# Two attention layers: softmax weights transposed by TensorE instead of by DMA

## The edit

TensorE transposes the high and the low f16 part of a unit, five chunks of 128 columns each, into the unit's own two score banks, read there as f16. ScalarE copies the high part from PSUM to SBUF, VectorE the low part. The transposing DMAs and the counts of their semaphores go. On TensorE the high part is turned first in the unit's step, the low part in the middle of the projection, and the scores of unit u+2 are now made after the miscellaneous items of the step; they wait for both copies of unit u.

```diff
         ident = sb("ident", [P, P])
+        ident16 = sb("ident16", [P, P], F16)
 ...
-        s_turned = [[sem(f"prob_turned{i}{s}") for s in range(TURNS)] for i in range(2)]
+        s_turned = [sem("prob_high_turned"), sem("prob_low_turned")]
+        s_taken = [sem("turned_high_taken"), sem("turned_low_taken")]
 ...
+        def turned(u, i):
+
+            return scores[:, u % 2, i, :].bitcast(F16)[:, 0:UP]
 ...
-            def turn(layer, b, u):
-
-                n = unit(layer, b, u)
-                if not is_int(n, TURNS):
-                    sp.wait_ge(s_pv, n - TURNS)
-                sp.wait_ge(s_phigh, n)
-                sp.dma_start_transpose(probT[HI][u % TURNS][:], parts[HI][u % TURNS][:])\
-                  .then_inc(s_turned[HI][u % TURNS], 16)
-                sp.wait_ge(s_plow, n)
-                sp.dma_start_transpose(probT[LO][u % TURNS][:], parts[LO][u % TURNS][:])\
-                  .then_inc(s_turned[LO][u % TURNS], 16)
 ...
                 pool.wait_ge(s_exp, n)
-                before = turns(layer, b, u) - 1
-                if not is_int(before, 0):
-                    pool.wait_ge(s_turned[LO][u % TURNS], before * 16)
+                if n > TURNS:
+                    pool.wait_ge(s_turned[LO], n - TURNS)
 ...
-                if not is_int(n, 2):
-                    pe.wait_ge(s_sub, n - 2)
+                if n > 2:
+                    for i in (HI, LO):
+                        pe.wait_ge(s_taken[i], n - 2)
 ...
+            def turn_prob(i, layer, b, u):
+
+                pe.wait_ge((s_phigh, s_plow)[i], unit(layer, b, u))
+                for c in range(CH):
+                    mm = pe.transpose(turned(u, i)[:, c * P:(c + 1) * P], parts[i][u % TURNS][:, c * P:(c + 1) * P],
+                                      ident16[:])
+                mm.then_inc(s_turned[i], 1)
 ...
-                    pe.wait_ge(s_turned[i][u % TURNS], turns(layer, b, u) * 16)
+                    pe.wait_ge(s_taken[i], n)
 ...
-                        last, after_next = (unit_at(m, layer, u + i) for i in (-1, 2))
+                        last, now, after_next = (unit_at(m, layer, u + i) for i in (-1, 0, 2))
+                        if now:
+                            turn_prob(HI, *now)
+
+                        def inside():
+                            do_misc(m, odd, layer, u, 0)
+                            if now:
+                                turn_prob(LO, *now)
+
+                        do_misc(m, odd, layer, u, 1, midway=inside)
                         if after_next:
                             make_scores(*after_next)
-                        do_misc(m, odd, layer, u, 1, midway=lambda: do_misc(m, odd, layer, u, 0))
 ...
-                before = turns(layer, b, u) - 1
-                if not is_int(before, 0):
-                    act.wait_ge(s_turned[HI][u % TURNS], before * 16)
+                if n > TURNS:
+                    act.wait_ge(s_turned[HI], n - TURNS)
 ...
+            def take_turned(i, layer, b, u):
+
+                n = unit(layer, b, u)
+                act.wait_ge(s_turned[i], n)
+                if n > TURNS:
+                    act.wait_ge(s_pv, n - TURNS)
+                act.activation(probT[i][u % TURNS].rearrange("p c r -> p (c r)"), turned(u, i),
+                               ACT.Copy).then_inc(s_taken[i], 1)
+
             def round_(m, odd):
                 for layer in range(2):
                     for u in range(UNITS):
-                        ahead = unit_at(m, layer, u + 1)
+                        now, ahead = (unit_at(m, layer, u + i) for i in (0, 1))
+                        if now:
+                            take_turned(HI, *now)
 ...
+            def take_turned_low(layer, b, u):
+
+                n = unit(layer, b, u)
+                dve.wait_ge(s_turned[LO], n)
+                if n > TURNS:
+                    dve.wait_ge(s_pv, n - TURNS)
+                dve.tensor_copy(probT[LO][u % TURNS].rearrange("p c r -> p (c r)"),
+                                turned(u, LO)).then_inc(s_taken[LO], 1)
 ...
-                        done, ahead = (unit_at(m, layer, u + i) for i in (-2, 1))
+                        done, now, ahead = (unit_at(m, layer, u + i) for i in (-2, 0, 1))
                         if ahead:
                             find_top(*ahead)
                         take_low(item_at(*step_before(m, layer, u), 0), odd)
                         if ahead:
                             subtract_top(*ahead)
+                        if now:
+                            take_turned_low(*now)
```

More of the change, by code:

```diff
@@ L149, in unit @@
         return b * (2 * UNITS) + (u + 1 + (UNITS if isinstance(b, int) and b == BLOCKS - 1 else 2 * UNITS))
[L151 to L157, removed]
     def unit_at(m, layer, u):
@@ L469, in round_ @@
                     for u in range(UNITS):
-                        ahead = unit_at(m, layer, u + 1)
-                        if ahead:
-                            turn(*ahead)
                         at = (layer, u)
@@ L533, in _ @@
                                pattern=[[-1, P]], channel_multiplier=1).then_inc(s_id, 1)
+            pool.wait_ge(s_id, 2)
+            pool.tensor_copy(ident16[:], ident[:]).then_inc(s_id, 1)
             pool.memset(minus_half[:], -0.5).then_inc(s_clear, 1)
@@ L691, in _ @@
         def _(pe):
-            pe.wait_ge(s_id, 2)
+            pe.wait_ge(s_id, 3)
             for q, l in enumerate(LAYERS):
```

## The computation

```python
def _L0_xattn_ref(x, xf, Wq, Wk, Wv, gamma_x, beta_x, gamma_f, beta_f):
    xn = layernorm(x, gamma_x, beta_x)
    fn = layernorm(xf, gamma_f, beta_f)
    q = (xn @ Wq).reshape(Bb, Tt, H, hd)
    k = (fn @ Wk).reshape(Bb, Nn, H, hd)
    v = (fn @ Wv).reshape(Bb, Nn, H, hd)
    attn = jnp.einsum('bthd,bnhd->btnh', q, k) * scale
    w = jax.nn.softmax(attn, axis=2)
    y = jnp.einsum('btnh,bnhd->bthd', w, v).reshape(Bb, Tt, Dd)
    return x + y
...
# layer 1: Q, K, V with biases, attention in the same way, then
    output = context @ W_o.T + b_o
    x = output + query
    return (x - mu) / jnp.sqrt(var + LN_EPS) * ln_gamma + ln_beta
```

## The kernel as it stood

| | |
|---|---|
| time before, median of 2 runs | 1119.64 us (1117.64 to 1121.63) |
| time of the profiled execution | 1118.15 us |
| its span | 1116.4 us |
| TensorE products, busy | 1010.8 us, 91% |
| TensorE weight loads, busy | 800.8 us, 72% |
| VectorE, busy | 894.2 us, 80% |
| ScalarE, busy | 632.7 us, 57% |
| GpSimd, busy | 721.0 us, 65% |
| DMA transposes | 512, 2.7 us each from issue to landing |

### Its profile

The page is one execution under the profiler, slowest core; times in us unless marked ns, Lnnn a source line. Parts: engine busy times, 40 slices in busy tenths (PEclk is TensorE's granted clock), DMA queues, the critical chain, the costliest instruction groups (busy, mean ns, idle before and its releaser), DMA issues.

```text
span 1116.4 us, 27304 instructions
## 1 busy us (share of the span) xinstructions
PE 1010.8 (91%) x10256; PEld 800.8 (72%) x10256; DVE 894.2 (80%) x1860; ACT 632.7 (57%) x991; POOL 721.0 (65%) x981
## 2 busy tenths in 40 slices
PE   5986979999899999999899999999899999998875
PEld 4774767777677777777777777777777777776764
DVE  5857678888888888888888888888888888888674
ACT  3435556556565656566566656565665656565451
POOL 4206354776857686776858685867767676858664
PEclk9977999999999999999999999999999999999998
DMA  7657376675858677686858587675857586675532
GB/s 260 210 137 147 95 145 132 122 165 109 175 110 155 123 169 138 118 168 109 178 105 170 108 176 133 136 150 119 172 113 164 108 178 125 131 118 110 104 81 81
DMA packets 394403, 154.75 MB, mean 139 GB/s; under 512 B 362733, under 2 KB 363245, under 8 KB 394273
## 3 DMA queue, kind: packets, MB, share of 16 engines
q1 hardware_dynamic: 394273, 153.02, 66.0%
HBM read 29.69 MB, written 21.32 MB: 46 GB/s over the span
## 4 chain that ended last, share of the span: by engine, by line
PE 67%; DVE 13%; issue 6%; POOL 5%; ACT 5%; DMA 4%; SPq 0%; POOLq 0%; DVEq 0%; ACTq 0%
PE misc L685 32%; PE misc L796 15%; PE heads_out L836 8%; PE scores L818 7%; PE misc L782 3%; DVE prob L1157 3%; DMA probT<-part 3%; DVE top L1149 2%; POOL part L608 2%; ACT part L954 1%; DVE xT L1129 1%; ACT prob L955 1%; ACT xT L937 1%; DVE zc L1119 1%; DVE stat L1134 1%
## 5 line engine op out<-in xcount | busy, mean ns | idle before, releaser
L608 POOL TENSOR_TENSOR part<-prob,part 128x616 f16<-128x616 f32 x256 | 337.0, 1317 | 287.1 <-ACT prob L955 285.2
L685 PE MATMUL misc<-xT,w_q 128*128 128x512 f32 x1536 | 398.7, 405 | 3.9 <-DVE xT L1129 3.9
L685 PEld LDWEIGHTS misc<-xT,w_q 128*128 128x128 f32 x1536 | 278.2, 189 | 73.3 <-DVE xT L1129 4.6
L954 ACT ACTIVATE part<-prob 128x616 f16<-128x616 f32 x256 | 182.8, 714 | 169.0 <-DVE prob L1157 167.0
L836 PEld LDWEIGHTS heads_out<-v_now,probT 128*128 128x128 f16 x3840 | 159.6, 99 | 116.7 <-issue 65.0
L836 PE MATMUL heads_out<-v_now,probT 128*128 128x66 f16 (+1 forms) x3840 | 188.6, 202 | 55.7 <-DVE zc L1175 25.5
L796 PE MATMUL misc<-w_o,cT 128*128 128x512 f32 x768 | 208.4, 411 | 13.6 <-DVE xT L1129 9.2
L1157 DVE TENSOR_TENSOR prob<-scores,top 128x616 f32<-128x616 f32 x256 | 203.5, 795 | 8.1 <-POOL part L608 3.4
L935 ACT ACTIVATE q_all<-misc,cols 128x512 f16<-128x512 f32 x128 | 87.9, 687 | 207.2 <-PE misc L685 207.2
L1149 DVE TENSOR_REDUCE top<-scores 128x8 f32<-128x616 f32 x256 | 199.5, 779 | 0.6 <-PE scores L818 0.4
L955 ACT ACTIVATE prob<-prob 128x616 f32<-128x616 f32 x256 | 180.1, 704 | 0.0
(11 more groups left out here) (89 smaller groups left out, 910.7 us busy)
## 6 DMA issues: line engine op xcount, KB each, us to landing
xnew<-x SPq DMA_DIRECT2D x64, 256.0 KB, 3.1
xin<-xnew SPq DMA_DIRECT2D x64, 256.0 KB, 2.6
result<-zc SPq DMA_DIRECT2D x64, 256.0 KB, 3.3
probT<-part SPq DMA_TRANSPOSE x512, 2.7
value_images<-v_now SPq DMA_DIRECT2D x2, 1584.0 KB, 7.9
v_now<-value_images SPq DMA_DIRECT2D x8, 396.0 KB, 3.8
x<-w_turned SPq DMA_DIRECT2D x3, 1024.0 KB, 7.8
k_now<-k_all SPq DMA_DIRECT2D x32, 38.5 KB, 2.2
```

What stands on the lines that cost most here:

```text
L608: pool.tensor_tensor(by_heads(parts[LO][u % TURNS][:, 0:UK]), by_rows(prob[u % 2]), by_heads(parts[HI][u % TURNS][:, 0:UK]), ALU.subtract) ...
L685: mm = pe.matmul(dst, w[a][:, k, g * P:(g + 1) * P], act[b][:, k, :], start=(n == 0), stop=(n == 3 * KC - 1))
L954: act.activation(by_heads(parts[HI][u % TURNS][:, 0:UK]), by_rows(p), ACT.Exp).then_inc(s_phigh, 1)
```

## Forecast, written ahead of the run

TensorE was taken to set the pace from about 70 us on. 1120 + 141 transposes + 16 short steps + 20 tighter loop - 16 DMA waits - about 16 idle time = 1265 us, range 1205 to 1320.

## On the chip

Slower: a run takes 19.0% more time than it did.

The changed kernel takes 1332.74 us, median of 2 runs (1330.75 to 1334.73), against 1119.64 us before: 1.190 times as long, with a 95% interval of 1.178 to 1.202. That is 213 us more. The predicted range was 1205 to 1320 us.

The account below looks back on a forecast made before the run.

Parts of the forecast that it names:

- Ten transposes a unit on an engine without room: On TensorE, busy 95 us of 100: ten f16 transposes at 55 ns, 0.55 us for each of 256 units, 141 us.
- 16 that idle time takes in: Over the whole kernel, TensorE's idle time was to take in about 16 us, subtracted from the sum.
- The tighter loop: Scores of a unit also wait for the copies of the unit two before and for GpSimd's low part: 20 us.
- VectorE's copy at 0.8 us: VectorE's 128x640 copy out of PSUM, estimated from 128x512 rows: 0.8 us, taking VectorE from 3.4 to about 4.2 us a unit.
- two engines both near full: VectorE at about 4.2 us a unit against TensorE's 4.4: waiting for each other, they lose more than one did.
- The four short steps of sixteen: Steps holding only transposes, about 3 us, paced by VectorE, grow by its 0.8 us: 16 us more in the sum.
- 16 us back from the DMA waits: Removing 512 transposing DMAs, for which TensorE waited 9.3 us between 300 and 900 us, gives about 16 us over the kernel.

## Review

### Why the prediction was wrong

The change costs 213 us for three reasons, of which the first two were run by themselves: TensorE has ten more transposes to do for each unit, the scores of a unit are made at the end of a step instead of its start, and the copies out of PSUM stand in the way. Ten transposes a unit whose results nobody reads, added to TensorE in the old order, made the kernel 87 us slower (1122.8 to 1210.0 us). Moving the scores behind the miscellaneous items, with no work added, made it 84 us slower (1121.0 to 1205.2 us). Both together came to 145 us (1268.0 us). The remaining 65 us of the changed kernel (1332.7 us) came with everything else in it: the copies out of PSUM and the waits for them, the transposes' real places and their waits for their data, less whatever the missing DMAs give back. Rounds of 16 units at a full granted clock tell the same without the clock's part in it: 61.9 us before, 68.0 with the transposes, 67.4 with the order, 72.0 with both, 75.9 with the whole change. The direction was forecast; the size was not: the prediction said 145 us more, and it was 213.

- **Ten transposes a unit on an engine without room, 141 us less 16 that idle time takes in: the price of one was right, the sum too large.** The prediction put ten at 0.55 us. Five take 0.25 to 0.26 us of the timeline, so ten take 0.51 us, and a step with a projection alone and no wait went from 4.05 to 4.64 us. But not every step is paced by TensorE, and alone they cost 87 us, where the prediction had 125 after the idle time.

- **The tighter loop at 20 us: this is the step that failed.** The prediction saw that the scores of a unit wait for the copies and for GpSimd's low part of the unit two before, but took it for a small extra and never priced the place where the scores are made. Before, TensorE made the scores of unit u+2 at the start of the step, and VectorE's search for the top was never kept waiting by them for long (0.4 us in the whole run). Now they come last, and VectorE finds the top right after. Behind this search stands the low part of a transposed block of activations. Making it frees a PSUM bank, for which TensorE's output projections wait, and once in a round of 16 units the next projection needs the low part itself. In the changed kernel TensorE idled 12.1 us for the bank and 7.1 us for the data between 300 and 900 us. With only the order changed, VectorE's search for the top waited 132.7 us for the scores in the same stretch, TensorE waited 19.9 us for the bank and 19.8 us for the division of the finished heads (7.1 and 11.3 us before), and a step with an output projection and a transpose took 5.53 instead of 4.76 us. GpSimd's low part mattered little: TensorE's transposes waited 3.3 us for it. Loop and copies, with the DMAs gone, cost 213 - 87 = 126 us beyond the transposes' own 87. The prediction had 20 for all that: 20 for the loop and 16 for the short steps, less 16 for the DMA waits. These 106 us too little, against 38 too much for the transposes, make the 68 us by which 1265 was short.

- **VectorE's copy at 0.8 us, and two engines both near full: the copy was too large by more than half, and fullness wasn't what cost.** It took 0.49 us, ScalarE's 0.70 us. The prediction had scaled it from f32 rows. The Trainium skill, VectorE: DVE Perf Modes, section "Why PSUM operands drop a tier", says that a PSUM operand limits VectorE to its first double-rate mode, and f32 data to the single rate. The trace agrees as far as it goes: 640 f16 elements took 490 ns, and 512 f32 elements of a two-operand operation took 667 ns. The cost came through the order of VectorE's operations more than through their load: VectorE was busy for only 75% of the span, and it waited 227.6 us for the low part's transposes. The program has it take its operations one after another, so the division of the finished heads and TensorE's scores of unit u+2 stand behind the copy. With that copy done twice the kernel took 1399.3 us: 67 us for 125 us of added work.

- **The four short steps of sixteen, about 3 us long, growing by VectorE's 0.8 us: seen, but undersized.** The three with two transposes of activations went from 2.44 to 3.67 us each, the one with a single transpose from 2.98 to 3.46 us. With the order changed alone the three took 3.08 us, with the unused transposes as well 2.99 us, and in the changed kernel the scores' wait for the copy stands in them (0.23 to 0.54 us each). A longer wait can move from place to place in this loop: with VectorE taking the low part before the top, TensorE's waits for the low part fell from 12.1 and 7.1 to 3.1 and 1.4 us, but the scores' wait for the copy rose from 10.9 to 19.9 us, and the kernel won 16 us, where 47 would have come if the first waits had gone and nothing else had moved.

- **16 us back from the DMA waits: not separable.** The wait for the transposed parts is gone from the list of the changed kernel, but no run took the DMAs away by themselves. With only the unused transposes added, TensorE's wait for the DMAs was already down from 9.3 to 3.0 us between 300 and 900 us.

The Trainium skill, VectorE: DVE Perf Modes, section "Rules for kernel authors", advises TensorE for a 128x128 transpose if PSUM will do as its target, and the DMA otherwise. Here the measurement goes the other way: the DMA transposes took 2.7 us each to land, but TensorE waited only 9.3 us for them in 600 us, while its own transposes alone cost 87 us. The same skill, Perfetto Trace Analysis, section "Optimization Strategy", says that a gap which repeats on the engine that should be full can point to too little SBUF or PSUM. The trace fits: before output projections, gaps of 0.56 and 1.09 us come back in each round, and they are waits for one of three banks. No run had a fourth bank; with VectorE's low part taken first these waits shrank from 12.1 to 3.1 us with three.

Two things stay open. The last 65 us weren't split by a run, between the scores' wait for the copies, the heads' division behind them, the places of the real transposes and the missing DMAs. By the lengths of the steps about half of them lie in the steps with two transposes (3.67 us, against 2.99 with order and unused transposes alone: 0.68 x 3 x 16 = 33 us). And real transposes with the scores still at the start of the step weren't tried: transposed parts and scores share their banks, so the scores can't be made before the copies are done. The unused transposes stood in for it.

### What to carry to other kernels

Work moved from DMA queues with time to spare to the engine that sets the pace is paid there, but price the order that comes with it as well: buffers that are now shared decide where in the step a producer may stand, and here this alone cost nearly as much as the added work (84 and 87 us; 5.5 and 6.1 us a round at the full clock). When a producer moves to the end of a step, follow its consumer's engine: what stands behind that consumer in program order, and whose buffer does it free? An engine with idle time can still hold up the loop when each of its operations waits in order.

### What was not expected of the hardware

Costs of the same loop don't add: 84 us and 87 us alone gave 145 us together, since added work fell into the waits. And the busy time of small transposes overstates them: the records give five 0.44 us, while the next group starts 0.25 us after them; doubling all of them added 133 us of TensorE's busy time (1177.6 to 1310.4 us) and 95 us to the kernel.
